# Attention in turns of four key tiles, with three PSUM banks handed out as a ring

**Trace summary.** How to read it: one execution, slowest core, us unless ns; L and a number is a source line. 1 busy time by engine, 2 the same in 40 slices (tenths; PEclk the granted TensorE clock), 3 DMA queues, 4 the chain that set the end, 5 groups by cost and what they waited for, 6 DMA issues and landing times. The chain is left out here.

```text
span 3744.2 us, 48449 instructions
## 1 busy us (share of the span) xinstructions
PE 3388.7 (91%) x19063; PEld 1781.8 (48%) x19065; DVE 2379.0 (64%) x2731; ACT 1686.9 (45%) x2081; POOL 2753.5 (74%) x1152
## 2 busy tenths in 40 slices
PE   5785688489999999999999499999999999998898
PEld 2232233245554545555455245455454545554798
DVE  5998699766666666666664556656665666662554
ACT  3321433144544544454455245454445455454454
POOL 1783187158888888888889288888888888898233
PEclk9887798699999999999999799999999999999899
DMA  0331133000000000000000100000000000000000
GB/s 24 135 112 34 59 119 106 28 28 1 4 1 4 4 1 4 1 4 1 2 1 1 40 3 1 4 4 1 4 1 4 1 4 2 1 1 12 26 18 15
DMA packets 61393, 76.08 MB, mean 20 GB/s; under 512 B 7274, under 2 KB 48820, under 8 KB 61108
## 3 DMA queue, kind: packets, MB, share of 16 engines
q1 hardware_dynamic: 59362, 72.71, 6.1%
q10 hardware_dynamic: 1810, 0.37, 0.1%
HBM read 66.24 MB, written 6.82 MB: 20 GB/s over the span
## 5 line engine op out<-in xcount | busy, mean ns | idle before, releaser
L1332 POOL TENSOR_TENSOR den_g<-den_g,p 128x1024 f32<-128x1024 f32 x896 | 2129.0, 2376 | 290.2 <-ACT p L1308 183.8
L992 DVE TENSOR_REDUCE quarters<-psum 128x2 f32<-128x1024 f32 x1024 | 1250.2, 1224 | 941.8 <-PE psum L985 932.1
L1308 ACT ACTIVATE p<-psum 128x1024 f32<-128x1024 f32 x1024 | 994.9, 1023 | 724.1 <-PE psum L1211 717.4
L1222 PE MATMUL psum<-p,v 128*64 128x512 f32 x4096 | 991.4, 605 | 0.0
L985 PE MATMUL psum<-k_main,q_main 64*128 64x512 f32 x2048 | 461.5, 446 | 13.4 <-DVE quarters L992 10.9
L1222 PEld LDWEIGHTS psum<-p,v 128*64 128x64 f32 x4096 | 248.5, 136 | 469.8 <-issue 316.2
L1211 PE MATMUL psum<-q_main,k_main 64*128 64x512 f32 x2048 | 407.2, 393 | 4.9 <-PEq L1122 4.9
L1211 PE MATMUL psum<-q_rest,k_main 64*128 64x512 f32 x2048 | 404.2, 390 | 0.0
L1211 PE MATMUL psum<-q_main,k_rest 64*128 64x512 f32 x2048 | 404.0, 390 | 0.0
L1211 PE MATMUL psum<-row_shift,row_ones 64*128 64x512 f32 x2048 | 403.3, 389 | 0.0
L985 PEld LDWEIGHTS psum<-k_main,q_main 64*128 64x128 f32 x2048 | 193.2, 184 | 361.7 <-issue 198.6
(11 more groups left out here) (258 smaller groups left out, 3298.6 us busy)
## 6 DMA issues: line engine op xcount, KB each, us to landing
c_sb<-bc_rows SPq DMA_DIRECT2D x64, 512.0 KB, 3.5
work<-bc_rows SPq DMA_DIRECT2D x32, 512.0 KB, 4.9
resid<-in_resid SPq DMA_DIRECT2D x8, 256.0 KB, 3.7
x_mid<-resid SPq DMA_DIRECT2D x8, 256.0 KB, 2.6
xa<-x_mid SPq DMA_DIRECT2D x8, 256.0 KB, 3.4
x_tok<-x_mid SPq DMA_DIRECT2D x8, 256.0 KB, 3.7
x_mid<-x_tok SPq DMA_DIRECT2D x8, 256.0 KB, 2.7
x<-x_mid SPq DMA_DIRECT2D x8, 256.0 KB, 2.8
```

Source lines behind the costliest of these rows:

```text
L992: return nc.vector.reduce_max(quarters[:, :, n], max_banks.rearrange("p (h k) -> p h k", h=2), X_AXIS)
L1222: last = nc.tensor.matmul(o_bank[hi(h), :], vv[:, kt, hi(h)], p[:, u % LIVE, h, :], start=(kt == 0), stop=(kt == KT - 1))
L1308: nc.scalar.activation(flat(p[:, u % LIVE]), s_bank(u), ACT.Exp, scale=float(DH) ** -0.5).then_inc(p_ready, 1)
L1332: nc.gpsimd.tensor_tensor(sums, first, src, ALU.add).then_inc(added_g, 1)
```

**Timings so far.**

- time: 3746.86 us (median of 3)
- profiled execution: 3746.36 us, span 3744.2 us
- busy over the span: TensorE 91%, GpSimd 74%, VectorE 64%, ScalarE 45%
- six stretches of 100 us in the attention: TensorE 99.8%, GpSimd 88%, VectorE 62%, ScalarE 50%
- one group, from the third projection on TensorE (L1020) to the same one of the next group: 1561.08 to 1601.54 us
- exponential, ScalarE L1308: mean 1023 ns
- maxima read, VectorE L992, 1,024 columns: mean 1224 ns
- sum of `p`, GpSimd L1332, 15 a group: mean 2376 ns
- a second maximum of a round on TensorE, and VectorE's read of it: start at 1604.81, and at 1605.27 us

**Task.**

```python
# x: (2, 2048, 128), HEADS = 16, DIM_HEAD = 64
q, k, v = x @ Wq, x @ Wk, x @ Wv          # each (2, 16, 2048, 64)
scale = 1.0 / np.sqrt(np.sqrt(DIM_HEAD))
scores = jnp.einsum('bhqd,bhkd->bhqk', q * scale, k * scale)
weights = jax.nn.softmax(scores, axis=-1)
out = jnp.einsum('bhqk,bhkd->bhqd', weights, v)
out = out.transpose(0, 2, 1, 3).reshape(b, s, HEADS * DIM_HEAD) @ Wo
```

**Patch.** TensorE goes in turns of four tiles: the scores of four tiles, with the four steps of maxima put in ahead of score steps 0, 5, 11 and 16 of the turn, then the values of four tiles. Scores still run two tiles ahead of the values. Banks 5, 6 and 7 form a ring of three: each half of a maximum (one head, one bank) and each other use takes the next bank, and waits for what stood in it three items earlier. VectorE reads a maximum as two passes of one bank each. A use stands between scores and values ("before", four a group) or behind the values ("behind", two a group). `p` has 10 buffers instead of 8. The last step of a score, not its first, waits for the shift row. In `find_max` the list `to` holds the two banks.

```diff
-LIVE = 8
+LIVE = 10
...
-BANK7_AT = {0: 0, 2: "den", 8: "out", 10: "shift", 12: 1, 14: 2}
+TURN = 4
+TURNS = KT // TURN
+LEAD_S = 2
+
+
+USES_AT = {(0, "before"): 0, (0, "behind"): "values", (1, "before"): "den", (2, "before"): "out",
+           (2, "behind"): "shift", (3, "before"): 1}
+TURNING = 3
+
+MAX_AT = (0, 5, 11, 16)
...
-def find_max(nc, max_banks, q, k, c, n):
+def find_max(nc, to, q, k, c, n):
+
 
     j, quarter = n // CHUNKS, n % CHUNKS
     for h in range(2):
-        last = nc.tensor.matmul(max_banks[:, piece(h)], q[hi(h), c * BANK + j * P:c * BANK + (j + 1) * P],
+        last = nc.tensor.matmul(to[h], q[hi(h), c * BANK + j * P:c * BANK + (j + 1) * P],
                                 k[hi(h), piece(quarter)], start=True, stop=True)
...
+    order = []
+    for i in turns:
+        order += [("max", u, h) for u in range(i * TURN, (i + 1) * TURN) if u in max_units for h in range(2)]
+        order += [("use", at_turn[i, place]) for place in ("before", "behind") if (i, place) in at_turn]
+    bank_of = {item: banks(psum, 5 + n % TURNING) for n, item in enumerate(order)}
+    in_front = {item: order[n - TURNING] for n, item in enumerate(order) if n >= TURNING}
+
+    freed = lambda k: sum(place == uses[k][3] for *_, place in uses[:k + 1])
...
+                def wait_for_bank(item):
+
+                    if item not in in_front:
+                        return
+                    what, at, *half = in_front[item]
+                    if what == "max":
+                        pe.wait_ge(max_read, 2 * at + half[0] + 1)
+                    elif uses[at][3] == "before":
+                        pe.wait_ge(freed_by_vector, freed(at))
+                    else:
+                        pe.wait_ge(freed_by_scalar, freed(at))
+
                 def maxes(u):
                     if u not in max_units:
                         return
-                    g, kt = units[u]
-                    to, n = max_step(g, kt)
+                    to, n = max_step(*units[u])
                     k, q = buffers(to, k_main, q_main)
-                    if u:
-                        pe.wait_ge(max_read, u)
-                    find_max(nc, max_banks, q, k, to % CHUNKS, n).then_inc(max_psum, 1)
-
-                def scores(u):
+                    for h in range(2):
+                        wait_for_bank(("max", u, h))
+                    find_max(nc, [bank_of["max", u, h] for h in range(2)], q, k, to % CHUNKS, n).then_inc(max_psum, 1)
+
+                def score_steps(u):
+
                     g, kt = units[u]
                     km, kr, qm, qr = buffers(g, k_main, k_rest, q_main, q_rest)
-                    if kt == 0 and g:
-                        pe.wait_ge(shift_read, 2 * g)
-                    if u >= 2:
-                        pe.wait_ge(p_ready, u - 1)
                     keys, cols = slice(kt * P, (kt + 1) * P), piece(g % CHUNKS)
                     terms = [(km[:, keys], qm[:, cols]), (km[:, keys], qr[:, cols]), (kr[:, keys], qm[:, cols]),
                              (row_ones[:], row_shift[:, g % 2, :])]
                     for i, (left, right) in enumerate(terms):
+                        if i == 0 and u >= 2:
+                            pe.wait_ge(p_ready, u - 1)
+                        if i == 3 and kt == 0 and g:
+                            pe.wait_ge(shift_read, 2 * g)
                         for h in range(2):
                             last = nc.tensor.matmul(s_bank(u)[:, piece(h)], left[hi(h)], right[hi(h)],
                                                     start=(i == 0), stop=(i == len(terms) - 1))
-                    last.then_inc(s_psum, 1)
+                        if i == len(terms) - 1:
+                            last.then_inc(s_psum, 1)
+                        yield
...
-                scores(0)
-                scores(1)
-                for u in range(0, len(units), 2):
-                    maxes(u)
-                    if u + 2 < len(units):
-                        scores(u + 2)
-                        scores(u + 3)
-                    maxes(u + 1)
-                    values(u)
-                    values(u + 1)
-                    if u in at_unit:
-                        use_bank7(at_unit[u])
+                        last = project(nc, bank, w, xaT, projection(what, g))
+                    last.then_inc(use_full, 1)
+
+                for u in range(LEAD_S):
+                    for _ in score_steps(u):
+                        pass
+                for i in turns:
+                    first = i * TURN
+                    ahead = range(first + LEAD_S, min(first + LEAD_S + TURN, len(units)))
+                    steps = (step for u in ahead for step in score_steps(u))
+                    for n in range(MAX_AT[-1] + 1):
+                        if n in MAX_AT:
+                            maxes(first + MAX_AT.index(n))
+                        next(steps, None)
+                    if (i, "before") in at_turn:
+                        use(at_turn[i, "before"])
+                    for u in range(first, first + TURN):
+                        values(u)
+                    if (i, "behind") in at_turn:
+                        use(at_turn[i, "behind"])
...
+                def weigh(u):
+
                     act.wait_ge(s_psum, u + 1)
                     if u >= LIVE:
                         act.wait_ge(pv_done, u - LIVE + 1)
                         old_g, old_kt = units[u - LIVE]
                         act.wait_ge(added_g, old_g * adds + max(old_kt, 1))
                     nc.scalar.activation(flat(p[:, u % LIVE]), s_bank(u), ACT.Exp, scale=float(DH) ** -0.5).then_inc(p_ready, 1)
-                    if kt == 1 and g:
-                        copy_outputs(g - 1)
-                    if u - 3 in at_unit:
-                        read_bank7(at_unit[u - 3])
+
+                for u in range(LEAD_S):
+                    weigh(u)
+                for i in turns:
+                    if (i - 1, "behind") in at_turn:
+                        read_use(at_turn[i - 1, "behind"])
+                    if i and i % TURNS == 0:
+                        copy_outputs(i // TURNS - 1)
+                    for u in range(i * TURN + LEAD_S, min((i + 1) * TURN + LEAD_S, len(units))):
+                        weigh(u)
+                    if (i, "before") in at_turn:
+                        read_use(at_turn[i, "before"])
...
+                for i in turns:
+                    g = i // TURNS
+                    for u in range(i * TURN, (i + 1) * TURN):
+                        if u in max_units:
+                            to, n = max_step(*units[u])
+                            dve.wait_ge(max_psum, u + 1)
+                            for h in range(2):
+                                nc.vector.reduce_max(quarters[:, to % 2, h, n:n + 1], bank_of["max", u, h],
+                                                     X_AXIS).then_inc(max_read, 1)
+                    k = at_turn.get((i, "before"))
+                    if k is not None and uses[k][0] == "out":
+                        add_outputs(k)
+                    elif k is not None and uses[k][0] == "den":
+                        invert(k)
+                        normalise(k)
+                    elif k is not None:
+                        take_rest(k)
...
```

More of the change, by code:

```diff
@@ L1072, in _ @@
                         pe.wait_ge(max_read, s - 1)
-                    find_max(nc, max_banks(s), qm, km, c, n).then_inc(max_psum, 1)
+                    find_max(nc, [max_banks(s)[:, piece(h)] for h in range(2)], qm, km, c, n).then_inc(max_psum, 1)
                     if s in AFTER:
@@ L1133, in attention_pairs @@
     units = [(g, kt) for g in range(GC) for kt in range(KT)]
+    turns = range(GC * TURNS)
     uses = []
[L1136 to L1147, removed]
+    for i in turns:
+        g = i // TURNS
+        for place in ("before", "behind"):
+            what = USES_AT.get((i % TURNS, place))
+            if what in ("den", "out"):
+                if g:
+                    uses.append((what, g - 1, i, place))
+            elif what == "shift":
+                if g + 1 < GC:
+                    uses.append((what, g, i, place))
+            elif what is not None and g + CHUNKS < GC:
+                uses.append((what, g, i, place))
+    at_turn = {(i, place): k for k, (what, g, i, place) in enumerate(uses)}
+    use_of = {(what, g): k for k, (what, g, i, place) in enumerate(uses)}
+    projection = lambda what, g: 2 * CHUNKS + g % CHUNKS if what == "values" else 2 * (g % CHUNKS) + what
     max_units = [u for u, (g, kt) in enumerate(units) if max_step(g, kt)[0] < GC]
     adds = KT - 1
+    order = []
[5 more added lines that the diff above has]
+    freed = lambda k: sum(place == uses[k][3] for *_, place in uses[:k + 1])
     with Phase(nc, f"_{b}") as su:
@@ L1156, in attention_pairs @@
         (weights, out_weight, step, max_psum, max_read, shift_ready, shift_read, s_psum, p_ready, pv_done, added_g,
```

(102 more changed lines are left out.)

**After the run.** The edit saved 0.59% of the run time.

The kernel after takes 3726.26 us (median of 4 runs, 3724.25 to 3729.04), the kernel before 3748.37 us (4 runs): a ratio of 0.9941, with a 95% interval of 0.9925 to 0.9957. That is 22 us faster, where 32 us slower was forecast.

The account below looks back on a forecast made before the run. The prediction took TensorE, 99.8% busy, to bound the attention stage. Per group, 1.28 us saved against 1.75 us of new waits gave about +0.5 us, times 64 = +32 us: about 3780 us, range 3690 to 3835.

Parts of the forecast that it names:

- Fewer switches: In maxima and scores on TensorE, ten more pairs in the same run cost 2.29 us instead of 2.50: 0.21 saved a turn.
- third score's wait: In a turn's four scores, the third waits for the bank the first filled: 0.23 us lost a turn, refill included.
- The values of two more tiles in one run: In the values on TensorE, two more tiles cost 1.76 us instead of 1.87: 0.11 saved a turn.
- The wait of the use ahead of the values: Between scores and values, the use needs the third maximum's second half read, at 1.88 us against 1.72: 0.17 us lost.
- The shift's bank: The bank of the shift, released by two ScalarE copies, makes TensorE wait: estimated at 0.15 us a group.
- The named rival: On TensorE, waits fall into existing switch gaps, only 1.28 us a group counts: 3665 us; chance of faster 0.34.

**Why the prediction was wrong.**

The main cause of the measured gain is that TensorE no longer waits for the one bank of side work, bank 7. The prediction said that TensorE had no waits in the kernel before. It read the price of a group, 40.46 us, and its steps from a group whose three projections are values, which VectorE doesn't touch. In the others VectorE took the rest of a projection (what rounding leaves out of its first part) from bank 7 only behind a second read of maxima, until 1520.12 us, and the next use began at 1520.18, 1.99 us after the values' start instead of 1.87. Averaged over the groups a group takes 40.74 us. With that one reading moved a tile earlier, and nothing else, the kernel before took 3728.65 us against 3747.9, a ratio of 0.9942; the whole change has 0.9941. The move takes 0.35 us off a group, and the whole change 0.39. In the kernel after the wait is gone too: values followed by a use take 3.58 us, the same as values followed by a maximum.

This term was absent from the sum. It is 0.35 of the 0.86 us between the forecast of +0.47 us a group and the measured -0.39, and alone it would have left the forecast at +0.12. The other 0.51 us lies in sizes: the part of maxima and scores was to grow by 0.91 us a group and grew by 0.56, and values and uses were to shrink by 0.44 and shrank by 0.60. These sizes alone would have put the forecast at -0.04, about no change, so the gain needs the missing term.

The other steps, one by one:

- Fewer switches were to save 0.21 us a turn in the part of maxima and scores. They saved less. With the exponential cut to 768 of its 1,024 columns, which takes the third score's wait away, that part takes 4.86 us where no use follows, against 5.00 for two rounds of before: 0.14. No run isolates this term further.
- The values of two more tiles in one run were to save 0.11 us a turn. They saved more: 3.58 us against 2 x 1.87, so 0.15; with the denominators next to them in the same shape (128*64 both) the turn's values take 3.53. The values and the uses together fell by 0.60 us a group apart from bank 7's waits, where 0.44 was in the sum.
- The third score's wait, forecast at 0.23 us a turn, was right in place and size: 0.36 and 0.34 us between steps that else are 0.23 apart. With the shortened exponential the wait all but vanished (0.23 and 0.25) and the kernel took 3678.03 us instead of about 3726, 0.22 us a turn, while the kernel before didn't move with the same cut (3749.34 against 3747.9).
- The wait of the use ahead of the values, forecast at 0.17 us, was oversized. Two passes of 686 ns overlap and end after 1.29 us, not 1.37 (below), and the part takes 5.14 us with a use after it and 5.07 without one: 0.07 us.
- The shift's bank, forecast at 0.15 us a group, costs about 0.02: the part after the shift takes 5.16 us, the others 5.13 to 5.15.

So the rest of the change nets almost nothing. Against the kernel with only the reading moved, at 40.39 us a group, the kernel after has 0.56 us more in maxima and scores and 0.55 us less in values, and 0.05 less in the uses. These are sums read from traces; no run changes the turn's length alone. What the switches give is paid back at the banks. The named rival, that waits fall into gaps and the full 82 us of switches are won, is refuted by the visible wait of the third score.

This is the overlap of the two passes, in the timeline of VectorE in the kernel with turns of two:

```profile
1560.78 1.29 DVE L1436 TENSOR_REDUCE quarters<-psum 128x1 f32<-128x512 f32 x2 [0.78 <-PE psum L995]
```

The Trainium skill, in "TensorEngine Tiling (Array Packing)", section "Key Properties", says: "Mode switching requires drain". The traces fit that. Steps within a run of 64*128 matmuls are 0.23 us apart. From the last of them to values (128*64) it is 0.33 us, and from the first of them after a switch to the next 0.34. Values take 1.87 us up to a 64*128 matmul and 1.77 up to the denominators, which have their own shape.

**What to carry to other kernels.**

When an engine looks 99.8% busy, average its periods over many rounds before taking one as the price: a wait of a tenth of a microsecond ahead of some of the uses was worth as much as the whole restructuring. Look first for who frees the bank, and whether that reading can move ahead of another in its own engine's program. Longer runs of one matmul shape pay only if the buffers that feed the run last as long as it does; here the third of four scores waited for a bank, which cost 0.89 us a group and gave most of the gain back.

**What the runs showed that was not expected.**

The small subtraction that makes the shift row (128x8, VectorE) takes 2094 ns on average in the kernel before and 726 ns in the kernel after, in the same stretch of 400 us, for the same operands. Its end follows the GpSimd instruction that runs beside it. Here are the two, first in the kernel before, then in a kernel with turns of two tiles and the ring kept:

```profile
1544.93 2.36 POOL L1332 TENSOR_TENSOR den_g<-den_g,p 128x1024 f32<-128x1024 f32 x1
1545.25 2.07 DVE L1001 TENSOR_TENSOR shift<-maxima,shift 128x8 bf16<-128x8 f32 x1
```

```profile
1576.50 2.35 POOL L1384 TENSOR_TENSOR den_g<-den_g,p 128x1024 f32<-128x1024 f32 x1 [0.52 <-ACT p L1351]
1577.74 0.18 DVE L1009 TENSOR_REDUCE maxima<-quarters 128x8 f32<-128x32 f32 x1
1578.04 0.84 DVE L1011 TENSOR_TENSOR shift<-maxima,shift 128x8 bf16<-128x8 f32 x1
```

The traces of the six kernels hold 384 of these subtractions. 358 of them start while a GpSimd instruction has over 0.17 us to go, and every one of the 358 ends 24 to 36 ns after that instruction. The other 26 take 170 to 174 ns. The reduction just ahead, which has one operand, takes 0.18 us beside the same GpSimd instruction. In the kernels before and after, TensorE does not wait for the subtraction. In the turns of two it does: at 171 ns instead of 841 it would end 0.67 us earlier, which is all of the 0.67 us of idle time that the trace shows ahead of the shift's matmul. That is arithmetic; no run moved the GpSimd sum to try it.

The kernel with turns of two took 3822.95 us, 2% more than the kernel before. Of its two new waits one is the ring's: a ring of three banks passes the longest hold, here the denominators' 4.6 us (1560.66 to 1565.24), on to an item that had nothing to do with it, at 0.64 us a group and 0.12 of refill. The other, 0.74 us, is the shift row that comes late.
